# Two graph layers on one core: layer 0's closing blocks in another order, with blocks of layer 1 between the last of them

## The diff under test

`uJI` is block (J, I) of layer 0, `lJI` of layer 1, `cI` the closing block (7, I) of layer 0. Stage 7 before is u47 u57 u66 u65 u64 u63 u62 u61 u60 u67, and the flow before begins c6 u07 c5 u17 c4 u27 c3 u37 c2 c1 c0 c7, followed by layer 1 row by row in the order J = 6 5 4 3 2 1 0 7. After it, stage 7 and the flow's first 28 blocks are written out. Blocks (J, I) with J under 4 and those in `LATE_WHOLE` are whole; closings c3 and c7 become whole, c5 and c6 stay split.

```diff
-FILLS = {6: [], 5: [0], 4: [1], 3: [2], 2: [3], 1: [], 0: [], 7: []}
-ORDER = list(FILLS)
-
-LATE_WHOLE = {(LAST, I) for I in (4, 2, 1, 0)}
+ORDER = [6, 5, 0, 4, 3, 2, 1, 7]
+
+LATE_ORDER = ("c6 u47 c5 u57 c0 u67 c4 u61 c3 l60 c2 l50 c1 l00 c7 "
+              "l40 l61 l51 l30 l01 l20 l41 l10 l31 l70 l21 l11 l71")
+
+LATE_WHOLE = {(LAST, I) for I in (0, 4, 3, 2, 1, 7)}
...
+STAGE_7 = "u07 u17 u66 u65 u27 u64 u63 u37 u62 u60"
...
     flow = []
-    for e, I in enumerate(ORDER):
-        flow += [Use(0, J, LAST) for J in FILLS[I]] + [Use(0, LAST, I)]
-        flow[-1].completes = e
-    for s in range(NP):
+    for w in LATE_ORDER.split():
+        if w[0] == "c":
+            flow.append(Use(0, LAST, int(w[1])))
+            flow[-1].completes = ORDER.index(int(w[1]))
+        else:
+            flow.append(Use(0 if w[0] == "u" else 1, int(w[1]), int(w[2])))
+    for s in range(2):
+        [u for u in flow if u.layer == 1 and u.I == s][-1].completes = NP + s
+    for s in range(2, NP):
         flow += [Use(1, J, s) for J in ORDER]
         flow[-1].completes = NP + s
...
-                    if e >= LAST and o == BIAS1:
-                        add_bias(e - LAST)
+                    if e == LAST and o == BIAS1:
+                        add_bias(0)
+                    if LAST <= e < 2 * NP - 2 and o == BIAS1:
+                        add_bias(e - LAST + 1)
...
             for n, u in enumerate(stages[LAST]):
-                if n == 2:
+                if n == 0:
                     save_rowsum(LAST - 1)
                     scale_features(LAST - 1)
...
-                if e >= NP + 2:
-                    pe.wait_ge(proj_seen, e - 1)
+                if e >= NP:
+                    pe.wait_ge(proj_seen, e - 1 if e >= NP + 2 else e - NP + 3)
...
-                    if u.I == 0:
-                        pe.wait_ge(proj_seen, 4)
+                    if u.J == ORDER[0]:
+                        pe.wait_ge(proj_seen, u.I + 1)
+                    if u.I < 2:
                         pe.wait_ge(x1_ready, ORDER.index(u.J) + 1)
```

More of the change, by code:

```diff
@@ L81, in sequence @@
     program = []
-    for items in EARLY_ORDER:
+    for items in EARLY_ORDER + [STAGE_7]:
         kinds = [(w[0], int(w[1:-1] or 0), int(w[-1])) for w in items.split()]
         program.append([Use(0, J, I) if kind == "u" else Sum(kind, J, I) for kind, J, I in kinds])
[L85 to L90, removed]
+    last_stage = program.pop()
+    for t in range(len(program), LAST):
+        items = [Use(0, J, t) for J in range(2)] + [Use(0, t - 1, I) for I in range(t - 1, -1, -1)] + [Use(0, J, t) for J in range(2, t)]
+        items.insert(len(items) - ROWSUM_BEHIND, Sum("r", 0, t))
         program.append(items)
+    program.append(last_stage)
     flow = []
-    for e, I in enumerate(ORDER):
-        flow += [Use(0, J, LAST) for J in FILLS[I]] + [Use(0, LAST, I)]
-        flow[-1].completes = e
-    for s in range(NP):
+    for w in LATE_ORDER.split():
[7 more added lines that the diff above has]
+    for s in range(2, NP):
         flow += [Use(1, J, s) for J in ORDER]
@@ L725, in _ @@
                     scale_features(LAST)
-                lo_use(u, 0)
-                lo_use(u, 1)
+                if not u.whole:
+                    lo_use(u, 0)
+                    lo_use(u, 1)
             for n, u in enumerate(flow):
```

## The computation

```python
def layer0(x, A):                      # W, b
    A_hat = A + eye(4096)
    d = rsqrt(sum(A_hat, axis=1))      # 0 where the sum is 0
    return (d[:, None] * A_hat * d[None, :]) @ x @ W.T + b

def layer1(x, A):                      # kernel, bias, beta
    scale = 1 / (sum(A, axis=1) + beta)
    agg = A @ x + beta[:, None] * x
    return scale[:, None] * agg @ kernel + bias

x = layernorm(x + layer0(x, adj))
x = layernorm(x + layer1(x, adj))
```

## The kernel as it stood

| what | us |
|---|---|
| median of 3 runs | 489.87 (489.83 to 489.93) |
| the profiled execution | 488.8, its span 487.0 |
| TensorE busy | 441.1 (91%) |
| VectorE busy | 359.4 (74%) |
| ScalarE busy | 249.1 (51%) |
| DMA | 161.43 MB, mean 332 GB/s over the span |

### Its profile

The page is one execution under the profiler, slowest core; times in us unless marked ns, Lnnn a source line. Parts: engine busy times, 40 slices in busy tenths (PEclk is TensorE's granted clock), DMA queues, the critical chain, the costliest instruction groups (busy, mean ns, idle before and its releaser), DMA issues.

```text
span 487.0 us, 5026 instructions
## 1 busy us (share of the span) xinstructions
PE 441.1 (91%) x1768; PEld 287.6 (59%) x1768; DVE 359.4 (74%) x533; ACT 249.1 (51%) x325; POOL 47.7 (10%) x62
## 2 busy tenths in 40 slices
PE   4588979999988978998999988999999999999992
PEld 0022424444465556677766565787878788888861
DVE  0020719297998899689645679998999999998982
ACT  1000000003456077376334677978696969696941
POOL 1010000000200200001011112010202020102020
PEclk9859989999999998999999998999999999999997
DMA  8999999899995999999488776899999999996000
GB/s 340 412 422 418 418 422 420 329 421 375 425 375 203 424 417 380 422 421 420 163 280 291 260 245 237 329 354 380 359 391 359 374 357 385 364 375 250 0 23 22
DMA packets 24505, 161.43 MB, mean 332 GB/s; under 512 B 2848, under 2 KB 3104, under 8 KB 5408
## 3 DMA queue, kind: packets, MB, share of 16 engines
q1 hardware_dynamic: 23328, 159.02, 83.3%
q10 hardware_dynamic: 1152, 2.10, 1.1%
HBM read 159.01 MB, written 2.10 MB: 331 GB/s over the span
## 4 chain that ended last, share of the span: by engine, by line
PE 49%; DVE 19%; DMA 13%; ACT 8%; issue 4%; SPq 4%; POOL 3%; POOLq 0%; DVEq 0%; ACTq 0%
PE bank L765 19%; DVE low_blocks L548 12%; PE bank L781 9%; PE bank L782 8%; PE bank L783 8%; DMA staging_blocks<-adj_in 5%; ACT hi_a L403 4%; DMA blocks<-adj_in 4%; DMA blocks<-rows_in 2%; SPq L336 2%; PE bank L798 2%; PE bank L835 2%; ACT feat L431 2%; DVE work L614 1%; DMA early_blocks<-rows_in 1%
## 5 line engine op out<-in xcount | busy, mean ns | idle before, releaser
L548 DVE TENSOR_TENSOR low_blocks<-blocks,hi_a 128x1024 fp32r<-128x1024 f32 x168 | 199.4, 1216 | 19.6 <-ACT hi_a L403 19.4
L403 ACT ACTIVATE hi_a<-blocks 128x1024 fp32r<-128x1024 f32 x168 | 167.9, 1050 | 28.4 <-PE bank L783 22.4
L781 PE MATMUL bank<-hi_a,hi_x 128*128 128x512 f32 x256 | 103.6, 405 | 6.0 <-DVE low_blocks L548 5.5
L782 PE MATMUL bank<-low_blocks,hi_x 128*128 128x512 f32 x256 | 100.4, 392 | 0.0
L783 PE MATMUL bank<-hi_a,lo_x 128*128 128x512 f32 x256 | 100.4, 392 | 0.0
L765 PE MATMUL bank<-blocks,scaled 128*128 128x512 f32 x208 | 91.9, 594 | 0.0
L765 PEld LDWEIGHTS bank<-blocks,scaled 128*128 128x128 f32 x208 | 39.1, 190 | 45.0 <-issue 43.7
L781 PEld LDWEIGHTS bank<-hi_a,hi_x 128*128 128x128 f32 x256 | 48.4, 189 | 24.1 <-DVE low_blocks L548 13.6
L781 PE MATMUL bank<-hi_a,hi_y 128*128 128x512 f32 x112 | 46.5, 415 | 9.7 <-DVE low_blocks L548 5.8
L783 PEld LDWEIGHTS bank<-hi_a,lo_x 128*128 128x128 f32 x256 | 48.3, 189 | 10.5
L782 PEld LDWEIGHTS bank<-low_blocks,hi_x 128*128 128x128 f32 x256 | 48.6, 190 | 9.0
(11 more groups left out here) (83 smaller groups left out, 388.3 us busy)
## 6 DMA issues: line engine op xcount, KB each, us to landing
blocks<-adj_in SPq DMA_DIRECT2D x120, 1024.0 KB, 6.3
early_blocks<-adj_in SPq DMA_DIRECT2D x12, 1024.0 KB, 14.0
staging_blocks<-adj_in SPq DMA_DIRECT2D x5, 1024.0 KB, 10.9
blocks<-rows_in SPq DMA_DIRECT2D x5, 1024.0 KB, 8.3
late_y_blocks<-adj_in SPq DMA_DIRECT2D x4, 1024.0 KB, 5.8
feat<-x_in SPq DMA_DIRECT2D x8, 256.0 KB, 13.2
out<-work ACTq DMA_DIRECT2D x8, 256.0 KB, 3.9
late_y_blocks<-rows_in SPq DMA_DIRECT2D x1, 1024.0 KB, 17.5
```

Of the source, the lines that this page charges most:

```text
L403: nc.scalar.activation(hi_a[:, half % NHI, :], slot_of(u.load.slot)[:, h * HALF:(h + 1) * HALF], ACT.Copy).then_inc(hi_ready, 1)
L548: nc.vector.tensor_tensor(low_of(u.load.slot)[:, here], slot_of(u.load.slot)[:, here], hi_a[:, half % NHI, :].bitcast(f32), ALU.subtract). ...
L781: nc.tensor.matmul(dst[:, :], hf, ha, start=start and kk == 0, stop=False)
L782: nc.tensor.matmul(dst[:, :], hf, la, start=False, stop=False)
```

## Expected

TensorE was taken to bound the kernel where the change acts. The sum: 6.4 us regained from the hole, 1.2 us added by whole closings, 0.7 us left over: 489.9 - 4.5 = 485.4 us, range 482.5 to 489.5 us.

## On the chip

The kernel now needs 1.1% less time.

The changed kernel took 483.74 us in the median (483.14 to 486.5), the kernel before 489.90 us beside it: ratio 0.9885, 95% interval 0.9847 to 0.9924. Run again in a later comparison it took 485.53 us against 489.39 us, ratio 0.9926 (0.9900 to 0.9952). So it is faster, by 4 to 6 us. The profiled execution took 483.14 us, its span is 481.3 us against 487.0 us.

What follows compares the result with a forecast made beforehand.

Steps and rivals of the forecast that it cites:

- Term 1: End of layer 0, 280 to 310 us: TensorE's hole of 6.4 us is regained, an estimated 0.7 us left.
- Term 2: Closings on TensorE: six whole instead of four, a whole block 3.43 us against 2.82 us split, adding 1.2 us.
- Term 3: The stage before the closings: its order changes too, and nothing was counted for it.
- The side named against the forecast: Eight closings' chains among two rows' splits delay those, short waits return, clock falls: about 492 us; chance of slower 0.13.

## Afterwards

### Why the prediction was right, and where its sum was off

Forecast was 485.4 us, faster by 4.5 us; measured 483.74 us, and 485.53 us in a second comparison. The forecast held that TensorE runs dry where layer 0 ends, because the normalisation chains of the last closings follow one another on ScalarE and VectorE, and that blocks put between the closings fill that hole. This mechanism held. Of the sum's terms the first was mis-sized in both its parts and a third was left out; these errors cancelled, so that the total came out so near is in part luck.

**The cause.** At the end of layer 0 in the kernel before, the last projections came 4.33, 3.63 and 3.63 us apart, but the small operations of one closing took 6.0 us a round (6.6 us in the next one), and the chains fell behind: normalisation on ScalarE (1.66), then on VectorE the residual of a later closing (1.13), a subtraction for a split block (1.13), statistics (0.78) and another subtraction (1.12), then the next normalisation. On VectorE each stands behind the one before it in the list. The step from ScalarE to VectorE is a wait for a buffer: the residuals lie in `z`, which has two halves, so a residual waits until the closing two before it is normalised (`vec.wait_ge(normed, e - 1)` in `residual`). A third half was not tried. In each such round VectorE finishes two half-block subtractions, which give TensorE 2.72 us of work. Between 288.31 and 294.34 us, behind the last projection, TensorE did that much and lost 3.3 us, 0.34 and 2.40 us of them in waits for VectorE. VectorE was busy 8.5 us of 10 there: the order of the operations held TensorE, not the amount. The change puts a block between all closings, 7.06 us apart, and the round's 6.0 us fit.

With the three blocks of layer 1 between the last closings moved behind them and rows 0 and 1 of layer 1 again one after the other, but the new stage 7, the new order of closings and the six whole closings kept, the kernel took 489.65 us against 489.84 us before: the gain was gone, and the 2.40 us wait was back. That run takes back two things at once. That the closings' spacing is what it lost is read from its trace, where TensorE waits at the end of layer 0 for subtractions alone; what taking back the alternation of rows costs is another wait, for new rows (below). Closings close together with rows 0 and 1 alternating were not run. On VectorE's order the Trainium skill, "PSUM — Partial Sum Buffer", section "Engine vs sequencer instructions", says "ScalarE/VectorE/GpSimdE queues are strict FIFO"; the traces agree, subtraction and statistics run in the order of the list.

**The second half of the cause.** The forecast counted two blocks between the end of a chain and the first block of layer 1 that needs its rows. They are there in the changed kernel, and its TensorE never waits for new rows; but it is the alternation of rows 0 and 1 that puts them there. With the closings spread as in the change, but row 0 first and then row 1, the kernel took 493.60 us, and TensorE waited 2.84 and 5.83 us for new rows of the last closings.

**Term 1, the hole: 6.4 us, of which 0.7 us would be left.** Both sizes were wrong, and the errors went opposite ways. From the first closing to the end of layer 1's row 1 the kernel before spent 9.3 us that were not work. The forecast took 107 matmul records from 280 to 310 us against 136 at the steady pace. Start by start, 8.3 us were lost in that window and 0.9 us behind it: 16 of the 107 records are the short ones (0.11 us) of two projections, more than the steady pace has, and records on the edge of two windows were counted twice. Afterwards 3.6 us are left (4.6 us in a second trace), behind the chain of the last closing, c7: VectorE waits for ScalarE up to 305.44 us, whose next rounding stands behind c7's normalisation, and then subtracts to 322 us nearly without a gap. Part of this is GpSimd: its two operations in c7's chain took 1.09 and 1.80 us, those of the closing before 0.20 and 1.01 us. In the second trace they took 2.83 and 1.01 us, 0.94 us more from start to end, and 1.0 us more of the hole was left. Whether a whole block behind c7 would help was not tried. Another 1.7 us come back in row 2 (25.06 against 23.39 us): rows 0 and 1 close 9 us apart instead of 23, so two sets of residuals and statistics fall among the subtractions of one row. In the two runs that kept the rows one after the other row 2 took 23.4 us. Net 9.3 - 3.6 - 1.7 = 4.0 us, forecast 5.7.

**Term 2, two more whole closings: 1.2 us.** In TensorE's own work it is 2 x (3.43 - 2.72) = 1.4 us. With the two split again the kernel took 484.16 us beside 485.53 us for the changed kernel, the intervals overlapping; some of the saved work came back as waits.

**Term 3, the stage before: nothing counted.** This step failed. In the old order of that stage TensorE lost 2.2 us between the sums of row 6 and the first closing, 1.37 us of them in one wait at 226 us for VectorE, which has ten split blocks in a row; the new order has four whole blocks among them and loses 0.1 us. So TensorE now does 2.1 us more work in the same time (41.93 against 41.85 us). That offset what term 1 had too much. With the old stage put back the trace shows 2.06 us more up to the last closing; the time, 486.89 us, doesn't tell it from the scatter of the runs.

The sum by the traces: -4.0 + 1.4 - 2.05 = -4.65 us; measured from row 6's sums to the last projection 271.32 - 275.95 = -4.63 us, and -3.33 us in the second trace, which has the longer chain of c7. The first trace also began that stretch 0.8 us earlier, in instructions that the change doesn't touch, so its last projection comes 5.5 us earlier. The side named against the forecast, chains that hold up the splits of two rows with the clock falling again, did happen as waits (3.6 + 1.7 us), but they were smaller than the hole they replaced, and the clock stayed at its upper level there.

### What to carry to other kernels

Where a chain of small operations over several engines closes each piece of a stage, compare the chain's round (here 6.0 us, read between two normalisations in the chain of waits) with the main engine's work between two closings. Where the round is longer, put blocks of the next stage between them, and enough of a further row that no block needs rows whose chain has just begun. Look also for a link of the round that is only a wait for a buffer; what more halves would bring was not measured here. Measure a hole from mark to mark as time less known work; a count of matmul records in windows found 6.4 of 9.3 us. The Trainium skill, "Perfetto Trace Analysis", section "Optimization Strategy", says that interleaving regimes with different most-contended engines can help; here it did, 4 to 6 us of 490, and in the row-by-row order it cost 3.8 us.

### What the runs showed of the hardware that wasn't expected

**GpSimd beside VectorE.** In all eight traces the small add on GpSimd that opens a closing's root (line 388 of the changed kernel, 128 x 4 numbers) took 0.20 us in the 55 cases in which no two-tensor operation of VectorE, such as the subtraction, was running as it began, and 0.55 to 2.83 us in the 73 in which one was. For the power behind it (line 392) it was 1.01 us in 61 cases and 1.26 to 2.07 us in 67. An operation of VectorE that began after it did not lengthen it: c1's power ran its 1.01 us from 290.10 us, and a subtraction began at 290.24 us.

**Starts before the change.** Up to 199 us the traces name the same instructions in the same order on every engine, yet row 6's sums began between 200.56 and 204.15 us in the traces, and in the two traces of the changed kernel itself at 200.56 and 202.84 us. The granted clock differs there. Windows of the changed kernel, then of the kernel with row 0 first and then row 1:

```profile
70.00:75.00 5.00, 5.00 (x18) 2.81 (x19) 2.39 (x9) 0.00 (x0) 1.20 (x2) 1.00 1.00 416
...
90.00:95.00 5.00, 5.00 (x26) 2.25 (x19) 0.00 (x0) 0.60 (x1) 0.00 (x0) 1.00 0.91 338
```

```profile
70.00:75.00 5.00, 5.00 (x13) 2.93 (x14) 2.07 (x8) 0.00 (x0) 1.21 (x2) 0.56 1.00 416
...
90.00:95.00 5.00, 5.00 (x30) 1.52 (x29) 0.00 (x0) 0.50 (x1) 0.00 (x0) 1.00 0.23 62
```

At 0.56 TensorE runs most of those 5 us at the lower of its two levels, 1.2 GHz, after it had been busy 3.04 of the 5 us before; at 90 us the transfers fall to 62 GB/s, and row 3's sums came 3.4 us later than in the changed kernel (97.84 against 94.42 us), row 6's 3.6 us later. That the slow stretch causes the delay is not shown: the three traces with the old stage 7 have a granted clock of 0.66 or 0.67 from 65 to 70 us and their sums began at 201.0 to 201.4 us, and the second trace of the changed kernel has 0.66 in the same window and began 1.5 us or more behind them. Why the starts differ is left open. The Trainium skill, "TensorE: Matmul & The Clock Gate", section "What's actually happening", says that the number of slow matmuls at a start varies from run to run of the same kernel; the two traces of the changed kernel fit that, with a granted clock of 0.59 and 0.66 from 15 to 40 us.
